# Decoder layer on one core: row maxima as contraction rows of the queries, masked key planes written by DMA

### Which function is being tuned?

```python
q8, q_scale = act_quant(q)      # x / (max|x| / 448), rounded to float8_e4m3
k8, k_scale = act_quant(k)
scores = jnp.einsum('bhqd,bhkd->bhqk', q8, k8) * (q_scale * k_scale) / jnp.sqrt(hd)
attn = jax.nn.softmax(scores, axis=-1)
out = jnp.einsum('bhqk,bhkd->bhqd', attn, v8) * v_scale
x = layernorm(x + out @ W_out + b_out)
x = layernorm(x + mix(ctx_512, x))     # top-k of similarities decides the mixing matrix
x = layernorm(x + experts(x))
```

### Which lines change?

- The selector matmul of the key scores goes. The planes of kmask get two constant rows of ones for each head, in the half of the partitions that its keys don't use, and the queries (q8, now qx) are kept twice, each copy with one half of the channels and with the two parts of the negated maxima of its four heads in rows of the other half.
- GpSimd writes the two halves of qx with two subtracts instead of one, and from batch 2 on clears the rows of the maxima first.
- The planes of kmask are zeroed once, at the start; after that the 16 rows of a head are written by DMA, from one tile in SBUF to the other, 8 transfers a batch, issued by SyncE (4 of batch 0 by ScalarE).
- The maxima are split, transposed and copied in two halves of 8 heads each; ScalarE copies them into qx, where VectorE copied them into mT before. Key scores of the first heads of batch 0 come ahead of the last query scores of the batch.
- VectorE's order at the start is adapted to this.

```diff
...
-        q8 = sb("q8", [P, 2, KC, S], BF16)
+        qx = sb("qx", [P, 2, 2, KC, S], BF16)
         kmask = sb("kmask", [P, 2, NH, S], BF16)
         v8 = sb("v8", [P, 2, QT, NH, SLOT])
         negm = sb("negm", [P, QT, NH])
-        mparts = sb("mparts", [P, QT, P], BF16)
-        mT = sb("mT", [P, 2, S], BF16)
-        warm = mT[:].rearrange("p b s -> p (b s)")
+        mparts = sb("mparts", [P, QT, KC, 2, HALF], BF16)
+        warm_ones = sb("warm_ones", [P, 512], BF16)
...
+        plan(("sim", 3), "SA1")
+
+        plan(("mT", 0, 1), "AV0")
+        plan(("mT", 1, 0), "AV1")
         for b in range(B):
+            if b != 1:
+                plan(("mT", b, 0), "ST0")
             for h in range(NH):
...
-            plan(("mT", b), "SA0")
+            if b == 1:
+                plan(("mT", 1, 1), "SA0")
...
+            sp.wait_ge(slots_zeroed, 2)
+            sp.wait_ge(consts, 8)
+            planes = kmask[:].rearrange("p b h s -> p (b h) s")
+            for hh in range(HG):
+                r = HALF * (1 - hh // 4) + PARTS * (hh % 4)
+                sp.dma_start(planes[r:r + PARTS, hh:2 * NH:HG, :],
+                             warm[r:r + PARTS, 0:S].unsqueeze(1).broadcast_to((PARTS, 2 * KC, S))).then_inc(ones_rows, 16)
+
+            def move_keys(b, first=0, last=HG):
+
+                sp.wait_ge(quantized[1], b + 1)
+                if b >= 2:
+                    full(sp, ("st", b - 2, NH - 1))
+                for hh in range(first, last):
+                    sp.dma_start(kmask[HD * hh:HD * (hh + 1), b % 2, hh:NH:HG, :],
+                                 k8[HD * hh:HD * (hh + 1), :, :]).then_inc(km_done[hh // 4], 16)
+
+            move_keys(0, 0, HG // 2)
...
             for b in range(B + 1):
+                if b + 2 < B:
+                    move_keys(b + 2)
...
+                elif kind == 0:
+                    if b >= 2:
+                        full(pool, ("st", b - 2, NH - 1))
+                        for u in range(2):
+                            row = HALF * (1 - u)
+                            pool.memset(qx[row:row + 4 * PARTS, b % 2, u, :, :], 0.0).then_inc(rows_cleared, 1)
+                            pool.wait_ge(rows_cleared, 2 * (b - 2) + u + 1)
+                    for u in range(2):
+                        half = slice(HALF * u, HALF * (u + 1))
+                        pool.tensor_tensor(qx[half, b % 2, u, :, :], *(m[half, 0, :].rearrange("p (k s) -> p k s", k=KC)
+                                                                       for m in (qs, qm)), ALU.subtract).then_inc(quantized[0], 1)
+                        pool.wait_ge(quantized[0], 2 * b + u + 1)
+                    return
...
                 else:
-                    if kind == 0 and b >= 2:
-                        full(pool, ("st", b - 2, NH - 1))
-                    if kind == 1:
-                        for g in range(KC):
-                            pool.wait_ge(km_done[g], HG * b)
-                    dst = q8[:, b % 2] if kind == 0 else k8[:, :, :]
+                    for u in range(2):
+                        pool.wait_ge(km_done[u], 16 * 4 * b)
+                    dst = k8[:, :, :]
...
                 src = full(act, ("v", n))
                 release(act.copy(vraw[:, 2 * n:2 * n + 2, :], src[:, :].rearrange("p (t c) -> p t c", t=2)), ("v", n))
-            def spread_keys(b, g, first=0, last=HG):
-
-                if first == 0:
-                    act.wait_ge(consts, 9)
-                    act.wait_ge(quantized[1], b + 1)
-                    if b >= 2:
-                        full(act, ("st", b - 2, NH - 1))
-                for h in range(first, last):
-                    act.activation(kmask[:, b % 2, g * HG + h, :], k8[:, g, :], ACT.Copy,
-                                   scale=headmask[:, h:h + 1]).then_inc(km_done[g], 1)
+            def move_keys_first():
+
+                act.wait_ge(slots_zeroed, 2)
+                act.wait_ge(quantized[1], 1)
+                for hh in range(HG // 2, HG):
+                    act.dma_start(kmask[HD * hh:HD * (hh + 1), 0, hh:NH:HG, :],
+                                  k8[HD * hh:HD * (hh + 1), :, :]).then_inc(km_done[1], 16)
+
+            def maxima_out(b, g):
+
+                src = full(act, ("mT", b, g))
+                for u in range(2):
+                    row = slice(HALF * (1 - u), HALF * (1 - u) + 4 * PARTS)
+                    ins = act.copy(qx[row, b % 2, u, g, :], src[row, 0:S // 2].bitcast(BF16))
+                release(ins, ("mT", b, g))
...
+            scale_qkv(0, 2)
+            weigh_sim(0)
+            for n in range(4, NWG):
                 weights_out(n)
+            maxima_out(0, 0)
             scale_wout()
-            exponentials(0, 0, 8)
+            exponentials(0, 0, 6)
+            maxima_out(0, 1)
+            exponentials(0, 6, 8)
             scale_qkv(1, 2)
             exponentials(0, 8, 12)
             attended(0, 0)
             exponentials(0, 12, NH)
             attended(0, 1)
+            maxima_out(1, 0)
...
                     exponentials(b + 1, 0, 4)
                 if nxt:
+                    maxima_out(b + 1, 1)
                     attention_across(b)
...
+                if second:
+                    maxima_out(b + 2, 0)
...
-            dve.memset(warm, 0.0).then_inc(warm_set, 1)
+            dve.memset(warm, 1.0).then_inc(warm_set, 1)
+            dve.memset(kmask[:, 0, :, :], 0.0).then_inc(slots_zeroed, 1)
+            dve.memset(qx[:], 0.0).then_inc(slots_zeroed, 1)
...
-            def spread_keys(b, g, first, last):
...
-                for h in range(first, last):
-                    dve.tensor_scalar(kmask[:, b % 2, g * HG + h, :], k8[:, g, :], headmask[:, h:h + 1], None,
-                                      ALU.mult).then_inc(km_done[g], 1)
...
-            def split_maxima(b):
-
-                read_out(dve, ("s", b, NSF - 1))
-                read_out(dve, ("s", b, NSF - 2))
+            def split_maxima(b, g):
+
+                read_out(dve, ("s", b, NSF // 2 * g + NSF // 2 - 1))
+                read_out(dve, ("s", b, NSF // 2 * g + NSF // 2 - 2))
                 if b >= 1:
-                    full(dve, ("mT", b - 1))
-                dve.tensor_copy(mparts[:, :, 0:NH], negm[:, :, :]).then_inc(mparts_done, 1)
-                dve.wait_ge(mparts_done, 2 * b + 1)
-                dve.tensor_tensor(mparts[:, :, NH:2 * NH], negm[:, :, :], mparts[:, :, 0:NH], ALU.subtract).then_inc(mparts_done, 1)
-
-            def maxima_across(b):
-                src = full(dve, ("mT", b))
-                if b >= 2:
-                    full(dve, ("st", b - 2, NH - 1))
-                release(dve.tensor_copy(mT[:, b % 2, :], src[:, 0:S // 2].bitcast(BF16)), ("mT", b))
+                    full(dve, ("mT", b - 1, g))
+                n = 2 * (KC * b + g)
+                whole = negm[:, :, g * HG:(g + 1) * HG].rearrange("p t (u j) -> p t u j", u=2)
+                high, low = (mparts[:, :, g, :, i:4 * PARTS:PARTS] for i in range(PARTS))
+                dve.tensor_copy(high, whole).then_inc(mparts_done, 1)
+                dve.wait_ge(mparts_done, n + 1)
+                dve.tensor_tensor(low, whole, high, ALU.subtract).then_inc(mparts_done, 1)
...
+            row_maxima(0, 0, 6)
             rounders(1, 0)
-            row_maxima(0, 10, NSF)
-            split_maxima(0)
-            maxima_across(0)
+            row_maxima(0, 6, 9)
+            split_maxima(0, 0)
+            row_maxima(0, 9, 13)
             rounders(0, 2)
+            row_maxima(0, 13, NSF)
+            split_maxima(0, 1)
             row_maxima(1, 0, 4)
-            spread_keys(1, 1, 0, HG)
-            row_maxima(1, 4, 8)
-            topk_rounds(0, 6, 7)
+            topk_rounds(0, 7, 8)
+            row_maxima(1, 4, 9)
+            split_maxima(1, 0)
             rounders(1, 2)
-            row_maxima(1, 8, 12)
-            topk_rounds(0, 7, 8)
-            row_maxima(1, 12, NSF)
-            split_maxima(1)
-            maxima_across(1)
+            row_maxima(1, 9, NSF)
+            split_maxima(1, 1)
...
-                if b == 0:
-                    spread_keys(b + 2, 0, 0, HG)
...
                     hidden(b, f)
+                    if second and f == 2:
+                        split_maxima(b + 2, 0)
...
                 if second:
-                    split_maxima(b + 2)
+                    split_maxima(b + 2, 1)
...
             def query_scores(b, first, last):
                 if first == 0:
-                    pe.wait_ge(quantized[0], b + 1)
+                    pe.wait_ge(quantized[0], 2 * (b + 1))
+                    if b == 0:
+                        pe.wait_ge(ones_rows, 16 * HG)
                 for i in range(first, last):
                     g, t, hp = i // (2 * HG // 2), (i // (HG // 2)) % 2, i % (HG // 2)
-                    if t == 0:
-                        pe.wait_ge(km_done[g], HG * b + 2 * hp + 2)
+                    u = hp // 2
```

(138 more changed lines are left out.)

30 lines of the change are left out of this document (4 added, 26 removed).

### What does the profiler show before the change?

The page is one execution under the profiler, slowest core; times in us unless marked ns, Lnnn a source line. Parts: engine busy times, 40 slices in busy tenths (PEclk is TensorE's granted clock), DMA queues, the critical chain, the costliest instruction groups (busy, mean ns, idle before and its releaser), DMA issues.

```text
span 254.3 us, 4353 instructions
## 1 busy us (share of the span) xinstructions
PE 229.3 (90%) x1495; PEld 170.3 (67%) x1503; DVE 197.5 (78%) x604; ACT 132.0 (52%) x238; POOL 97.4 (38%) x122
## 2 busy tenths in 40 slices
PE   7999997768889895999999999999999999899990
PEld 2554755534466573877775777878678988689980
DVE  0399698889978989999998899989968775662114
ACT  3444559987759847313776797448544320013100
POOL 8700043440924550244234514469621083121721
PEclk9999999999999999999999999999999999999997
DMA  5799000000000000500000033000000600006001
GB/s 150 248 357 261 5 0 0 1 0 3 0 3 1 3 0 1 187 3 0 3 3 0 3 86 143 1 3 0 3 0 3 225 6 3 0 1 227 3 0 41
DMA packets 10207, 12.54 MB, mean 49 GB/s; under 512 B 1821, under 2 KB 9418, under 8 KB 9674
## 3 DMA queue, kind: packets, MB, share of 16 engines
q1 hardware_dynamic: 10186, 12.27, 15.2%
HBM read 11.18 MB, written 1.09 MB: 48 GB/s over the span
## 4 chain that ended last, share of the span: by engine, by line
PE 51%; DVE 30%; ACT 7%; issue 5%; DMA 3%; POOL 2%; POOLq 0%; DVEq 0%; ACTq 0%
PE MU L1227 8%; PE MG L1227 6%; DVE negm L820 6%; DVE top L744 3%; DVE work L749 3%; PE ST L1170 3%; PE AV L1186 3%; PE SA L1240 3%; ACT kmask L550 3%; PE AV L1075 3%; DVE pre L878 3%; PE ST L1172 2%; PE MU L1240 2%; DMA cb<-comb_dram 2%; DVE kmask L811 2%
## 5 line engine op out<-in xcount | busy, mean ns | idle before, releaser
L561 ACT ACTIVATE wgu_expo_silu<-ST,cexp 128x512 f32<-128x512 f32 x64 | 42.1, 688 | 17.5 <-PE ST L1172 15.8
L433 POOL TENSOR_TENSOR wd_hid<-hid,cb 128x256 f32<-128x256 f32 x40 | 28.0, 729 | 53.2 <-DMA cb<-comb_dram 33.7
L820 DVE TENSOR_REDUCE negm<-SA 128x2 f32<-128x512 f32 x64 | 41.2, 682 | 1.4 <-PE SA L1155 1.3
L388 POOL TENSOR_TENSOR qs<-qs,qm 128x512 f32<-128x512 f32 x11 | 14.2, 1294 | 56.9 <-DVE qm L791 56.9
L1170 PE MATMUL ST<-q,kmask 128*128 128x256 bf16 x128 | 31.1, 275 | 2.5 <-ACT wgu_expo_silu L561 1.9
L1172 PE MATMUL ST<-mT,sel 128*128 128x256 bf16 x128 | 30.8, 273 | 0.0
L589 ACT ACTIVATE wgu_expo_silu<-MG 128x512 f32<-128x512 f32 x20 | 11.9, 597 | 34.5 <-PE MG L1227 34.4
L744 DVE MAX8 top<-work 128x8 f32<-128x256 f32 x72 | 26.8, 413 | 0.0
L409 POOL TENSOR_TENSOR rstd<-vare,halfneg 128x2 f32<-128x2 f32 (+1 forms) x16 | 10.4, 650 | 42.0 <-DVE vare L847 41.8
L902 DVE TENSOR_TENSOR hid<-MU,wgu_expo_silu 128x512 f32<-128x512 f32 x20 | 13.8, 690 | 16.2 <-PE MU L1227 15.6
L749 DVE MATCH_REPLACE8 work<-top,work 128x256 f32<-128x256 f32 x64 | 25.7, 408 | 0.0
(11 more groups left out here) (207 smaller groups left out, 515.7 us busy)
## 6 DMA issues: line engine op xcount, KB each, us to landing
cb<-comb_dram SPq DMA_DIRECT2D x4, 1152.0 KB, 5.7
x_sb<-in_x_dram SPq DMA_DIRECT2D x2, 512.0 KB, 4.8
wgu_expo_silu<-in_L_ffn_w_gate_dram SPq DMA_DIRECT2D x1, 1024.0 KB, 8.7
wgu_expo_silu<-in_L_ffn_w_up_dram SPq DMA_DIRECT2D x1, 1024.0 KB, 7.7
wd_hid<-in_L_ffn_w_down_dram SPq DMA_DIRECT2D x2, 512.0 KB, 5.8
out_dram<-yo SPq DMA_DIRECT2D x8, 128.0 KB, 1.9
wqkv_avT_attn<-in_L_attn_W_qkv_dram SPq DMA_DIRECT2D x1, 512.0 KB, 5.1
ctx_sb<-in_ctx_dram SPq DMA_DIRECT2D x2, 128.0 KB, 5.1
```

The costliest lines, as they stand in the source:

```text
L433: ins = pool.tensor_tensor(hid[:, 2 * f + i, :], hid1[:, n % RING, i, :], cb[:, e, :], ALU.mult)
L561: release(act.activation(expo[:, h % ER, :, :], src[:, :].rearrange("p (t s) -> p t s", t=QT), ACT.Exp, scale=cexp[:, 0:1]), ("st", b, h))
L820: release(dve.tensor_reduce(negm[:, t, h:h + 2], src[:, :].rearrange("p (h s) -> p h s", h=2), AX.X, ALU.max, negate=True), ("s", b, i))
```

### How fast was the old version?

| | before |
|---|---|
| time, median of 3 runs | 256.42 us (256.33 to 256.97) |
| profiled execution, time | 256.01 us |
| profiled execution, span | 254.3 us |
| TensorE busy | 229.3 us (90%) |
| VectorE busy | 197.5 us (78%) |
| ScalarE busy | 132.0 us (52%) |
| GpSimd busy | 97.4 us (38%) |
| share of the chain that ended last | TensorE 51%, VectorE 30%, ScalarE 7% |

### What was expected?

TensorE was taken to bound the last batch's full stage, VectorE's chain the two stages before. Gains of 3.4 + 1 + 3 + 2.5 + 1.1 less 2.6 made 8.4 us: 248.0 us from 256.4, range 242.0 to 253.0.

### Faster or slower?

The edit cost 2.3% of the run time.

The changed kernel takes 261.78 us, the median of four runs (261.61 to 264.23), beside 256.38 us of the kernel before. The ratio is 1.0228, with a 95% interval of 1.0166 to 1.029: it is slower, by 5.4 us. The profiled execution took 261.79 us with a span of 260.0 us; the span before was 254.3 us.

A forecast was written before the change was run, and what follows sets the result against it.

The forecast's parts named there:

- The start gains 3 us.: Start: 3 us gained in all, key scores beginning while the second half of the maxima is reduced, first query scores waiting longer.
- TensorE is full from 180 to 200 us, so the stage of the last batch gains 3.4 us.: Last batch's full stage: TensorE never pauses, so nearly all of about 3.5 us of removed maxima matmuls, 3.4 us, is gained.
- TensorE's lighter work gains 1 us in batch 0 and none in batch 1.: Batch 0's stage: 1 us gained, VectorE waiting for TensorE now and then; batch 1's: none, its chain being VectorE's.
- The key copies of 3.72 us ahead of the routing of batch 0 are worth 2.5 us.: Between norm and routing of batch 0: 3.72 us of masked copies leave, counted as 2.5 because routing then waits for TensorE.
- The 1.1 us counted for ScalarE's key copies in batch 1: Batch 1: masked copies of 1.13 us leave ScalarE on the chain, counted as a gain of 1.1 us.
- GpSimd's second subtract and clears cost 1.3 us in batch 0 and in batch 1.: Ahead of the second norm's power: two query subtracts plus two clears delay batch 0 and batch 1 by 1.3 us each.
- The way to the slower side: Start: queries some 2.7 us later and slow key copies delay row maxima; with GpSimd's delay doubled, 259 us; chance of slower 0.08.

### Why was the prediction wrong?

**The main cause.** The change is slower because its start, up to VectorE's first residual of batch 0, is 4.4 us longer: 85.6 us in place of 81.3. Two things around TensorE account for it. First, ScalarE issues four of the key transfers at 0.61 to 0.72 us each, and TensorE waits 2.95 us for copies behind them. Second, in the new order TensorE waits 1.3 to 2.2 us three times for a split half of the row maxima, and behind its waits the granted clock is at the lower level, 1.2 GHz, for part of the start; in the routing of batch 1, behind a wait of 2.51 us, that cost 1.64 us more. With the four issues moved to SyncE the kernel took 258.6 us, 0.8% over the kernel before in place of 2.3%; with the pauses filled by matmuls of ones as well it took 255.0 us, 0.7% under it, at a clock of 1.00 in every stretch from 45 to 200 us. GpSimd's longer query step is the third cost: it comes ahead of the second norms, delays the normalized tokens x2, from which the routing starts, by 0.95 and 0.94 us, and so lengthens the pause of batch 1.

**"The start gains 3 us."** This step failed by over 7 us: the start lost 4.4. The prediction counted what left VectorE (1.65 us of key copies) and the overlap of maxima and key scores, and allowed a longer wait for GpSimd and DMA, but it put at nothing the time that a DMA takes of the engine that issues it, and a slower clock behind TensorE's pauses. Here an issue holds ScalarE for 0.61 us or more, and the four stood right ahead of the copies that the similarities wait for. The Trainium skill ("DMA: Bandwidth & Descriptors", Issuing engines are not separate DMA queues) says that issuing from several engines saves only the sequencer's time, which it calls usually small beside the DMA itself; in this trace one issue is a third of the 1.9 us in which such a transfer landed, and the four together, 2.64 us, are longer than it. Part of the gain is there once both costs are gone: with issues moved and pauses filled the start is 1.2 us shorter than before, 80.05 against 81.25 us. That is less than the 3 us counted, and how much of it is the overlap is not shown.

**"TensorE is full from 180 to 200 us, so the stage of the last batch gains 3.4 us."** This step failed: that stage, from the router's weights of batch 1 to those of batch 2, took 48.87 us after and 48.33 before. TensorE was full because expert outputs filled it, and the chain that ended last did run along it; but VectorE's chain ran close beside it, from the heads' output to x2 with no longer pauses than 0.23 and 0.81 us for the norms' powers:

```profile
185.41 0.73 DVE L886 TENSOR_SCALAR x<-pre,mv,rstd 128x256 f32<-128x256 f32 x2 [0.81 <-POOL rstd L409]
186.59 0.60 PE L1075 MATMUL AV<-ident,x 128*128 128x128 f32 x4
```

In the kernel before, x2 was ready at 186.14 us and TensorE took it up at 186.59, so by an estimate from these two lines only 0.45 us was to be had from a lighter TensorE. After the change the chain runs along VectorE there: TensorE has 1.7 us of idle time from 180 to 200 us, 1.21 of it waiting for x2, and the stage is no shorter; VectorE's adjacency step took 2.79 us in place of 2.10 beside GpSimd.

**"TensorE's lighter work gains 1 us in batch 0 and none in batch 1."** The matmuls were worth something, though elsewhere. With each score matmul issued twice, the count of before, the kernel took 264.9 us, 3.2 us more than the change, of which 2.5 us are in the start, and none between the first residual of batch 0 and its router's weights. So the thinner scores do save time on the chain; what they cost in clock in the routing of batch 1, 1.64 us, is less. They are not the cause of the start's pauses, which stayed with the doubled count. What the prediction did not count is that an engine with slack pauses, and that TensorE can pay for a pause afterwards: behind 2.51 us of waiting, sixteen matmuls took 1.75 us that otherwise take 1.07.

**"The key copies of 3.72 us ahead of the routing of batch 0 are worth 2.5 us."** Right: the routing went from 8.81 to 5.97 us, 2.84 less. The 1.1 us counted for ScalarE's key copies in batch 1 did not come: with the clock kept up the routing of batch 1 took 7.05 us, as before, and from the weights of batch 1 to those of batch 2 it took 0.54 us more.

**"GpSimd's second subtract and clears cost 1.3 us in batch 0 and in batch 1."** Right in kind; the size was 0.95 and 0.94 us, since VectorE's multiply-adds ahead of it went from 2.88 to 1.86 us. Not foreseen was the 1.64 us behind it: with GpSimd's work as long as before (half of the heads of the last two batches on old queries) x2 came 0.94 us earlier, the clock stayed up, and the routing of batch 1 took 7.05 us in place of 8.69. That rests on one profiled run; the time of that kernel, 1.0102 of the one before, is not clear of the change's. Moving the norm's power ahead of GpSimd's work gained nothing, at 262.4 us: the routing behind it took 3.16 and 0.99 us longer, with VectorE steps slowed while GpSimd worked.

**The way to the slower side** that the prediction named, a start held up by late queries and key copies at 259 us, had the right place and the wrong mechanism. Queries and keys were there in time: the queries were done at 38.6 us, the last key transfer was issued by 37.9 us and such a transfer landed in 1.9, while the first query score came no earlier than 44.6. The engine that issued the keys was late with its copies.

**What stays open.** How the three costs add up exactly: all three removed together gave a ratio of 0.9953, no better than without the GpSimd part, and the start of the same code varied by up to 1.9 us between profiles with TensorE's clock. Untested is also how much of the start's waits comes from GpSimd's subtracts, beside which VectorE's cast of the maxima took 1.01 us in place of 0.18.

### What carries over to other kernels?

In this kernel a DMA issue held its engine for about 0.6 us, so issue from an engine that has nothing else to do, above all in a stretch where each copy is waited for. Before counting an engine's removed work as gain, look at what releases the next stage and how close behind the next chain runs: here the full TensorE was filled with expert outputs, and VectorE was 0.45 us behind it. And where TensorE loses work or its work is put in a new order, look for the pauses that appear: matmuls nobody needs, in six pauses of 1.2 to 2.5 us, were worth 1.5% here.

### What did the runs show of the hardware?

- A small DMA issue occupied ScalarE for 0.61 to 0.72 us and SyncE's queue for 0.59 us; the transfers of 16 KB landed after 1.8 to 2.3 us, most after 1.8.
- TensorE's clock fell behind waits of 2.51 and 2.54 us ahead of the routing of batch 1, and not behind 1.21 or 1.59 us at the same place; in the start of the run with the issues moved the matmuls were slow right behind a wait of 1.79 us with sparse work around it (0.63 us in place of 0.38).
- A GpSimd subtract of 64 x 512 took 1.30 us, one of 128 x 512 1.28 us: half the partitions saved nothing.
- VectorE's x2 (two instructions) took 0.73 us alone and 1.96 us beside GpSimd's next subtract and clears; its cast of half the maxima took 0.17 us alone and up to 1.01 us beside GpSimd's subtracts.
